# Cross-attention on eight cores: the result split between ScalarE and GpSimd, other orders and fillers in the first steps

## The edit

- `result` of samples 0 to 6 leaves VectorE: ScalarE adds the output bias out of PSUM into `y_biased` (two slots), and GpSimd adds the residual. VectorE keeps the result of the last sample. The mix of sample s + 2 now waits for `y_biased` instead of `y`.
- In the first steps: row maximum 0 goes ahead of the joined moments of samples 2 to 7, row maximum 1 ahead of their spread, and their variance behind the query copy of step 0. GpSimd takes their inverse root behind the division of step 0 instead of ahead of it. The output-value products and the copy of `u` move from step 0 to step 1, the copy ahead of the row maximum.
- The key biases go ahead of the filler and no longer share a function with the beta biases.
- `keep_busy` (fillers: 128x128 matmuls of ones, whose result nothing reads) gets other counts and places: 10 for 9, 2, 3 for 2, 1 for 3, and new ones, 4 ahead of the first scores and 3 in each of steps 2 and 3.
- The normalisation of samples 0 and 1 uses `tensor_scalar` instead of `scalar_tensor_tensor`. GpSimd's normalisations move from the second step of a sample to the fourth.

```diff
-KEEP_BUSY = {"mean": 9, "variance": 2, "weights": 2, "xhat": 3}
+KEEP_BUSY = {"mean": 10, "variance": 2, "weights": 3, "qk": 1, "queries": 4, "no_mix": 3}
...
 TensorE
             def project_values(n):
                 s, o = VALUE_ITEMS[n]
+                pe.wait_ge(u_ready, 1)
                 wait_shared_free(pe, ("value", n))
-                pe.wait_ge(u_ready, 1)
...
             def mix(s, steps, parts):
-                        pe.wait_ge(y_ready, s - 1)
+                        pe.wait_ge(y_biased_ready, s - 1)
...
             query_key_products()
-            keep_busy(KEEP_BUSY["xhat"])
-            query_key_biases()
+            key_biases()
+            keep_busy(KEEP_BUSY["qk"])
+            beta_biases()
             project_queries(0)
             project_queries(1)
+            keep_busy(KEEP_BUSY["queries"], score_banks[0][:, 0, :])
             scores(0)
             scores(1)
             sum_means(rest)
...
                 if i + 2 < STEPS:
                     scores(i + 2)
-                if i == 0:
+                if i == 1:
                     output_value_products()
+                if i in (2, 3):
+                    keep_busy(KEEP_BUSY["no_mix"], acc[0])
...
 ScalarE
+            def add_output_bias(s):
+                if s == 0:
+                    act.wait_ge(out_bias_ready, 1)
+                if s >= 2:
+                    act.wait_ge(y_ready, s - 1)
+                act.wait_ge(mixed, s + 1)
+                act.activation(y_biased[:, s % 2, :], acc[s % 2][:, 0:QH], ACT.Identity, bias=out_bias[:, 0:1]
+                               ).then_inc(y_biased_ready, 1)
...
                     copy_queries(query_item(i))
+                if i >= 2 * BLOCKS and i % BLOCKS == 0:
+                    add_output_bias(i // BLOCKS - 2)
+            add_output_bias(B - 2)
...
 VectorE
+                if n == 0:
+                    for s in samples:
+                        dve.tensor_scalar(xhat[:, s, :], x_sb[:, s, :], mean[:, s:s + 1], factor[:, s:s + 1],
+                                          ALU.subtract, ALU.mult).then_inc(xhat_first_ready, 1)
+                    return
...
             channel_moments(rest)
+            row_max(0)
             join_moments(rest)
-            row_max(0)
+            row_max(1)
             channel_spread(*NORMS[1])
-            row_max(1)
-            sample_variance(*NORMS[1])
             for i in range(STEPS + 1):
                 if i < STEPS - 1:
                     reciprocal(i)
                 if i == 0:
                     copy_queries(2)
+                    sample_variance(*NORMS[1])
                 if 1 <= i < STEPS - 1:
                     turn(i - 1)
+                if i == 1:
+                    copy_output_value()
                 if i + 2 < STEPS:
                     row_max(i + 2)
-                if i == 0:
-                    copy_output_value()
...
-                if i >= 2 * BLOCKS and i % BLOCKS == 0 and i < STEPS:
-                    result(i // BLOCKS - 2)
...
-            result(B - 2)
-            result(B - 1)
+            last_result()
...
 GpSimd
+            def result(s):
+                pool.wait_ge(y_biased_ready, s + 1)
+                pool.tensor_tensor(y[:, s, :], y_biased[:, s % 2, :], x_res_sb[:, s, :], ALU.add).then_inc(y_ready, 1)
...
             inverse_root(*NORMS[0])
-            inverse_root(*NORMS[1])
             for k in range(STEPS - 1):
                 divide(k)
+                if k == 0:
+                    inverse_root(*NORMS[1])
                 s = k // BLOCKS + FIRST_NORMALISED
-                if k % BLOCKS == 1 and s < B:
+                if k % BLOCKS == BLOCKS - 1 and s < B:
                     normalise(s)
+                if k > 2 * BLOCKS and k % BLOCKS == 2:
+                    result(k // BLOCKS - 2)
+            result(B - 2)
```

More of the change, by code:

```diff
@@ L147, in build @@
         v = sb("v", [P, B, KB, 2, C])
+        y_biased = sb("y_biased", [P, 2, QH])
         y = sb("y", [P, B, QH])
@@ L184, in build @@
         turned_ready, mixed = sem("turned_ready"), sem("mixed")
-        y_ready = sem("y_ready")
+        y_biased_ready, y_ready, last_y_ready = sem("y_biased_ready"), sem("y_ready"), sem("last_y_ready")
         first, rest = slice(0, PAIR), slice(PAIR, B)
@@ L212, in store @@
             def store(s):
-                sync.wait_ge(y_ready, s + 1)
+                if s < B - 1:
+                    sync.wait_ge(y_ready, s + 1)
+                else:
+                    sync.wait_ge(last_y_ready, 1)
                 sync.dma_start(out[:, s, :], y[:, s, :]).then_inc(stored, 16)
@@ L228, in _, with keep_busy @@
         def _(pe):
-            def keep_busy(n):
+            def keep_busy(n, bank=busy_bank):
                 for _ in range(n):
-                    pe.matmul(busy_bank[:, 0:P], ones[:, :], ones[:, :], start=True, stop=True)
+                    pe.matmul(bank[:, 0:P], ones[:, :], ones[:, :], start=True, stop=True)
             def query_key_products():
@@ L241, in query_key_products, with key_biases @@
                 mm.then_inc(qk_summed, 1)
-            def query_key_biases():
+            def key_biases():
                 pe.wait_ge(vec_loaded, 16)
@@ L250, in query_key_biases, with beta_biases @@
                                   start=True, stop=True)
+            def beta_biases():
                 pe.wait_ge(qk_ready, 1)
@@ L570, in turn_values, with last_result @@
                               shared_banks[:, :, 0:K].rearrange("r h (b k) -> r h b k", k=32)).then_inc(v_ready, 1)
-            def result(s):
+            def last_result():
+                s = B - 1
                 dve.wait_ge(mixed, s + 1)
                 dve.scalar_tensor_tensor(out=y[:, s, :], in0=acc[s % 2][:, 0:QH], scalar=out_bias[:, 0:1],
-                                         in1=x_res_sb[:, s, :], op0=ALU.add, op1=ALU.add).then_inc(y_ready, 1)
+                                         in1=x_res_sb[:, s, :], op0=ALU.add, op1=ALU.add).then_inc(last_y_ready, 1)
             dve.wait_ge(x_res_first_loaded, 16)
```

## What the kernel has to compute

```python
mu  = mean(x, axes=(channel, position)); var = var(x, the same axes)
xn  = (x - mu) * rsqrt(var + 1e-5) * gamma[:, None] + beta[:, None]
q   = Wq @ xn + bq                     # (H*C, S), cut into heads
k,v = Wkv @ ctx + bkv                  # (H*C, 256) each, cut into heads
att = softmax(q.T @ k / sqrt(C))       # per head, 256 x 256
y   = att @ v                          # per head, joined to (H*C, S)
out = x + Wo.T @ y + bo
```

## The kernel as it stood

| | before |
|---|---|
| time, median of 2 runs | 114.48 us (114.31 to 114.66) |
| the profiled execution: time / span of its slowest core (core 0) | 114.39 us / 112.0 us |
| spans of the eight cores | 108.7 to 112.0 us |
| mean granted clock of TensorE, by core | 0.969 to 0.984 |
| busy on core 0: PE, DVE, ACT, POOL | 96.8, 96.8, 73.7, 67.3 us |
| chain that ended last, by engine | DVE 71%, DMA 11%, PE 10%, ACT 3% |

### Profiler output for the unedited kernel

The page is one execution under the profiler, slowest core; times in us unless marked ns, Lnnn a source line. Parts: engine busy times, 40 slices in busy tenths (PEclk is TensorE's granted clock), DMA queues, the critical chain, the costliest instruction groups (busy, mean ns, idle before and its releaser), DMA issues.

```text
span 112.0 us, 2871 instructions; the slowest of 8 cores (108.7 to 112.0 us)
## 1 busy us (share of the span) xinstructions
PE 96.8 (86%) x1096; PEld 74.1 (66%) x1096; DVE 96.8 (86%) x166; ACT 73.7 (66%) x286; POOL 67.3 (60%) x44
## 2 busy tenths in 40 slices
PE   6969655997499998999899989998998999894961
PEld 6958524873377776777577767666775776474960
DVE  0315497979997999999999999999999999999971
ACT  0301219584987879798979897989798976665200
POOL 1020005959669776896698679867686766658200
PEclk9999999589859999999999999999999999999999
DMA  2964980000000000000000000000000000000001
GB/s 70 166 175 76 291 349 6 0 0 3 3 6 0 0 0 6 23 0 0 6 23 0 3 6 23 0 0 22 7 0 0 23 6 0 0 3 29 0 6 47
DMA packets 2605, 3.86 MB, mean 34 GB/s; under 512 B 416, under 2 KB 1824, under 8 KB 2592
## 3 DMA queue, kind: packets, MB, share of 16 engines
q1 hardware_dynamic: 2016, 3.15, 10.1%
q10 hardware_dynamic: 576, 0.53, 1.9%
HBM read 3.15 MB, written 0.52 MB: 33 GB/s over the span
## 4 chain that ended last, share of the span: by engine, by line
DVE 71%; DMA 11%; PE 10%; ACT 3%; issue 1%; ACTq 0%; DVEq 0%
DVE neg_max L529 27%; DVE turned L552 26%; DVE v L569 8%; DMA wq_sb<-wq 6%; PE score_banks L334 5%; DMA x_res_sb<-x_res_rest 5%; ACT probs L411 3%; DVE turned L562 2%; PE acc L356 2%; DVE y L574 2%; DVE probs L544 2%; PE shared_banks L302 2%; DVE recip L535 2%; DVE moments L452 1%; PE acc L268 1%
## 5 line engine op out<-in xcount | busy, mean ns | idle before, releaser
L411 ACT ACTIVATE probs<-score_banks,neg_max 128x256 f32<-128x256 f32 x128 | 58.9, 473 | 19.7 <-DVE neg_max L529 19.7
L641 POOL TENSOR_TENSOR probs<-probs,recip 128x1024 f32<-128x1024 f32 x31 | 58.7, 1892 | 18.8 <-DVE recip L535 18.7
L334 PE MATMUL score_banks<-ctx_sb,t 64*128 64x256 f32 x256 | 37.8, 416 | 3.0 <-ACT probs L411 1.8
L529 DVE TENSOR_REDUCE neg_max<-score_banks 128x4 f32<-128x1024 f32 x32 | 38.4, 1200 | 1.8 <-PE score_banks L334 1.7
L356 PE MATMUL acc<-turned,v 128*64 128x128 f32 (+1 forms) x576 | 34.6, 267 | 4.9 <-DVE turned L552 3.9
L356 PEld LDWEIGHTS acc<-turned,v 128*64 128x64 f32 x576 | 28.1, 138 | 14.6 <-DVE turned L552 8.5
L552 DVE STREAM_TRANSPOSE turned<-probs 128x1024 f32<-128x1024 f32 x30 | 36.7, 1222 | 0.0
L334 PEld LDWEIGHTS score_banks<-ctx_sb,t 64*128 64x128 f32 x256 | 24.0, 195 | 10.0 <-issue 6.2
L411 ACT ACTIVATION_READ_ACCUMULATOR probs<-score_banks,neg_max 128x1 f32 x128 | 26.2, 205 | 0.0
L431 ACT ACTIVATE t<-shared_banks,d_col 128x256 f32<-128x256 f32 x28 | 11.8, 484 | 3.5 <-PE shared_banks L302 3.5
L302 PE MATMUL shared_banks<-xhat,qk 64*128 64x256 f32 x60 | 10.8, 438 | 1.2 <-DVE v L569 1.2
(11 more groups left out here) (41 smaller groups left out, 24.1 us busy)
## 6 DMA issues: line engine op xcount, KB each, us to landing
x_sb<-x_rest SPq DMA_DIRECT2D x1, 768.0 KB, 6.9
ctx_sb<-ctx_rest SPq DMA_DIRECT2D x1, 768.0 KB, 8.1
out<-y SPq DMA_DIRECT2D x8, 64.0 KB, 1.6
x_res_sb<-x_res_rest SPq DMA_DIRECT2D x1, 384.0 KB, 5.3
x_sb<-x_first SPq DMA_DIRECT2D x1, 256.0 KB, 6.8
ctx_sb<-ctx_first SPq DMA_DIRECT2D x1, 256.0 KB, 7.0
wvo_sb<-wvo ACTq DMA_DIRECT2D x1, 256.0 KB, 7.2
wk_sb<-wk ACTq DMA_DIRECT2D x1, 128.0 KB, 3.3
```

The source lines that it names most:

```text
L334: mm = pe.matmul(score_banks[k % SCORE_SLOTS][:, o, K * half:K * half + K], t[r:r + C, s, BLOCKS * half + j, :, :], ctx_sb[r:r + C, s, :], ...
L411: ins = act.activation(probs[:, k % PROB_SLOTS, o, half, :], score_banks[k % SCORE_SLOTS][:, o, K * half:K * half + K], ACT.Exp, bias=neg_ ...
L529: dve.tensor_reduce(neg_max[:, k, :], score_banks[k % SCORE_SLOTS][:, :, :].rearrange("r o (t k) -> r (o t) k", t=2), AX.X, ALU.max, negat ...
L641: pool.tensor_tensor(rows, rows, recip[:, k, :].unsqueeze(2).broadcast_to([P, 4, K]), ALU.mult).then_inc(probs_ready, 1)
```

## A guess before measuring

The prediction took VectorE to bound the steady part, busy 10.00 of 10.00 us. Its sum was 114.5 - 1.5 (results) - 1.2 (first steps) = 111.8 us, between 110.2 and 113.5; 113.0 with nothing of the first steps.

## On the chip

Faster: a run takes 1.6% less time than it did.

The changed kernel took 113.34 us (median of 27 runs, 111.79 to 116.05) beside 114.81 us (26 runs) of the kernel before. The ratio is 0.9838 (95% interval 0.98 to 0.9876): faster by 1.6%, about 1.85 us.

A forecast was written before the change was run, and what follows sets the result against it.

The forecast's parts named there:

- faster by over 2%: Whole kernel: the outcome given chance 0.57, against 0.39 for within 2% and 0.04 for slower by over 2%.
- The part for the steady loop: Steady part, bounded by VectorE: six results leave its loop and give 1.5 us.
- Six results at 0.25 us of VectorE, 1.5 us: VectorE's steady loop: each result costs 0.25 us up to the reciprocal's start, not its 0.33; six give 1.5 us.
- Nothing is given back: ScalarE and GpSimd have over 1.2 us free in ten, and the accumulator is freed four steps early, so no loss.
- The first steps, 1.2 us of 1.7 waited: First steps: of VectorE's waits for scores, 0.34, 0.62 and 0.76 us, 1.2 of 1.7 us is taken as gain.
- If the second low stretch goes, the 0.76 goes too: Fillers in steps 2 and 3 close part of TensorE's idle; without that low-clock stretch VectorE's 0.76 us wait goes.
- the way to slower which the prediction had named: Fillers and later output-value products delay the first value projection at low clock, steps 2 to 6: over 2.5 us, 115.3 us.
- The first low stretch probably stays: no filler lies there: First steps: the low-clock stretch behind TensorE's idle from 14.5 to 18.4 us probably stays, as no filler lies there.

## Afterwards

### Why the prediction held although steps of it failed

The prediction said 111.8 us from 114.5, a gain of 2.7 us, and gave "faster by over 2%" the best chance. Measured was a ratio of 0.9838, 1.85 us: inside the range, in the right direction, but under the 2%. The part for the steady loop rests on a mechanism that was measured. That the rest of the sum came near is in good part luck: two of its steps failed, and what stood in for them was not foreseen.

**The main cause of the measured gain is the result's move off VectorE: 1.10 us, on every core.** With the result alone moved, VectorE's way from row maximum 8 to the last result took 70.42 us on every core for 71.52 before, as in the changed kernel; with the result alone moved back, it took 71.54 us again.

**Six results at 0.25 us of VectorE, 1.5 us: right mechanism, too large.** They gave 1.25 us ahead of the tail. Reading the cost from start to start (0.25) and not as the duration (0.33) was right: that is what goes from row maximum to reciprocal. But five samples gave 0.99 us and not 1.25, since the transpose and row maximum behind that place got 0.05 us longer. What lengthens them was not isolated; it is not the place of GpSimd's normalisations, as the period was 10.54 us with either.

**"Nothing is given back": failed at the tail.** GpSimd's result of sample 6 falls beside VectorE's last division, which reads two tensors in SBUF. It went from 0.69 to 0.83 us, and the tail from 8.83 to 8.98.

**The first steps, 1.2 us of 1.7 waited: failed.** The prediction wanted most of three waits of VectorE for scores back (0.34, 0.62 and 0.76 us on core 0). They were read rightly from that core, but two of them were the price of its low clock: in the old order at full clock only the 0.34 is there. The new orders moved the waits rather than closed them. The one of 0.34 grew to 0.53 at full clock (core 2), and where the clock was low, VectorE waited for the output-value products instead (core 5):

```profile
18.15 1.23 DVE L556 TENSOR_REDUCE neg_max<-score_banks 128x4 f32<-128x1024 f32 x1 [0.53 <-PE score_banks L340]
```

```profile
24.01 0.49 DVE L534 COPY u<-acc 128x128 f32<-128x128 f32 x2 [0.91 <-PE acc L274]
```

On cores at practically full clock (0.996 and more) the first steps took 23.16 us in the old order, on the one such core, and 23.40 to 23.60 us in the new. The new order gains 0.05 to 0.26 us up to row maximum 4 (12.37 to 12.58 for 12.63) and then loses 0.53 us between row maxima 6 and 7, for a reason that the prediction did not see: GpSimd's normalisation in the fourth step of a sample stands ahead of the division of step 4, and VectorE waits for it (0.43 us). With the normalisations alone put back in the second step, 0.49 us came back on every core. The move was in the diff, and GpSimd's 8.29 of 10 us busy could make it look harmless; in a step of 2.3 us a division of 1.9 and a normalisation of 1.2 do not fit.

**"If the second low stretch goes, the 0.76 goes too": partly.** With the fillers in steps 2 and 3 no profiled core had a low clock around row maximum 7. With only those fillers away it came back on one core of eight, on each of two chips, at 0.5 us, and with the four ahead of the first scores away too, on four of eight. But they have a price. Where the clock was low at row maximum 4, the way from row maximum 4 to 6 took over 6.2 us instead of 5.24 on all 15 such cores of 40 with the fillers, and 5.24 to 5.28 on all 9 of 24 without. At the low clock the three fillers take 1.65 us ahead of a value projection, and VectorE waits 0.93 us for it. That is nearly the way to slower which the prediction had named, at the second value projection and not the first, and at 1.0 us and not at over 2.5 (and its sum did not close: 113.0 and over 2.5 are over 115.5, not 115.3). No gain of these fillers was shown: without them the kernel was at 0.9855 and 0.9842 of the kernel before on two chips, with them at 0.9838 and 0.9757 on others.

**"The first low stretch probably stays: no filler lies there": it stays on half of the cores, and what lies ahead of it was missed.** A low stretch that begins at 16 to 20 us was on 8 of 8 profiled cores before and on 8 of 16 of the changed kernel. The prediction gave no worth to the four fillers ahead of the first scores. With the new orders and without these four the clock fell at 9.6 to 12.6 us on 9 of 16 profiled cores, once until 31 us; in all kernels with them on 4 of 48, and it was back by 15. Of all core runs without them 109 of 464 had a mean clock under 0.96, with them 22 of 448; 53 of 58 executions without them had at least one such core, 21 of 56 with them. Since the metric is the slowest of eight cores, this tail counts. What it is worth is less sure: leaving out all new fillers cost 0.83 us on one chip (113.64 for 112.81), leaving out these four cost 0.38 us more than leaving out the others on another chip, and in both pairs the intervals overlap. That part of the gain, if it is one, stands about where the prediction had put 1.2 us for the first steps, for another reason.

Together: of the 1.85 us, 1.10 are shown to be the result's. The other 0.75 (0.3 to 1.2 by the interval of the ratio) belong to the first steps, and their cause is not shown. The four fillers are the likeliest, at 0.4 to 0.8 us, less 0.2 to 0.4 for the orders at full clock. Against them stands that the changed kernel with only its results back on VectorE took 114.72 us (5 runs) beside 114.0 of the kernel before, no gain at all, and that the means over all executions of the two kernels are 1.14 us apart, which the result alone would give. The counts of the earlier fillers and the new operation of the first normalisation were not tried alone.

### What to carry to other kernels

Take work off the full engine by its start-to-start cost, and look for what the new owner does at the same moment in the shortest step and in the tail, not at its average load. Where the time is that of the slowest of several cores, compare the distribution of clocks and spans over all runs, since one profile of eight cores cannot tell a rare bad pattern from luck. A filler is work too: here the ones ahead of the first scores went with fewer cores at a low clock, and the ones ahead of a projection that VectorE needed cost 1.0 us wherever the clock was low.

### What the runs showed of the hardware

- A low clock lasted very different times on cores with the same program: on one core of the kernel without new fillers from 10.7 to 31 us, with TensorE busy 12.73 of the 14 us from 10 us on, on others of the same execution for 3.4 us. Between the cores of one profiled execution the spans differ by up to 5.8 us (107.4 to 113.2), through this and through when their data lands (first statistics of samples 2 to 7 at 10.6 to 13.6 us).
- Three fillers of 128x128 took 1.65 us at the low clock on one core, and where they stood ahead of a value projection the step was 1.0 us longer on every core with a low clock there (15), and on none of the 9 without the fillers.
- A division of 128x512 in SBUF on VectorE took 0.69 us alone, 0.83 beside a 0.46 us operation of GpSimd and 1.31 beside one of 1.89 us. GpSimd's 128x128 addition took 0.45 us in the steady part and 0.91 where it started beside that division.
